# A four-layer graph network on one core: the last rounds of two stages written apart, first gathers without copied indices, paired scalings and re-queued loads

## Chip, cores and metric

The kernel runs on one core of one Trainium2 chip. The metric is device time in microseconds (us), lower is better. One execution was profiled by the hardware; its timeline gives the durations used below.

## What is computed

`x` holds 10000 nodes of 512 features; there are 5000 edges (`src`, `dst`, sorted by `dst`) with 128 attributes, one of 8 types and a weight each. Four layers follow each other, each as `x = x + layer(relu(layernorm(x)))`:

```python
# layer 0: edge MLP, mean over incoming edges, node MLP
e = relu(concat([h[src], edge_attr]) @ W1 + b1) @ W2 + b2
agg = segment_sum(e, dst) / max(count(dst), 1)
y = relu(concat([h, agg]) @ W3 + b3) @ W4 + b4
# layer 1: attention with 8 heads of 64
p = h @ W.T
s = leaky_relu(p[src].a_src + p[dst].a_dst, 0.2) * (1 + et_emb[type]) * weight
alpha = exp(s - segment_max(s)) / segment_sum(...)
y = layernorm(segment_sum(alpha * p[src], dst) + h) * gamma + beta
# layer 2: degree-normalised sum with self loops
y = relu(segment_sum(norm * (h @ W2.T + b)[row], col))
# layer 3: edge-weighted sum, then a linear map
y = (segment_sum((h @ Wg)[src] * weight, dst) + bg) @ Wf.T + bf
```

## The kernel before

The program is nine stages, each built by one function and run one after another; between two stages all engines meet at a barrier (L104). They are `prepare` (a), `layer0_edges` (b), `layer0_nodes` (c), `layer1_messages` (d), `layer1_sums` (e), `layer1_nodes` (n), `layer2_edges` (f), `layer2_nodes` (g) and `layer3_edges` (h); the letter is the prefix of the stage's buffers and semaphores. Inside a stage every engine has its own instruction list, written by hand, and semaphores order them. SyncE issues loads and stores, GpSimd issues gathers (indirect DMAs, one row per partition), ScalarE does norms and the first half of each split, VectorE statistics, the second half of splits and residuals, TensorE transposes and matmuls. Every fp32 product is three matmuls (`three`, L134 to L139: high x high, high x low, low x high), so each operand is split into a high part (ScalarE) and the rest (VectorE).

Nodes come in 80 tiles of 128, in groups of 4 tiles: 20 node groups (`NG`), taken two at a time in 10 rounds (`NR`). A group's 4 tiles sit in one partition-major block, so a group store is 128 partitions of 4 rows. Edges come in 40 tiles (`ET`) of 128 windows, 10 groups (`EG`), 5 rounds (`ER`).

What the change touches, stage by stage:

- **c, `layer0_nodes`** (from L944). TensorE and ScalarE run `Fori(0, NR)`, a loop in hardware, over rounds r. Each round also prepares round r + 1: ScalarE takes root and norms (`norm_rows`), TensorE transposes 8 chunks (`turn_rows`, L1235), two after each output product of the second group, ScalarE (L1085) and VectorE (L1135) split them. The last round does the same for a round 10 that no one uses, on group 0 and 1 loaded once more by SyncE (`load_round`). The result `x1` has 512 features and two columns for the next norm (1/std and -mean/std), stored by group (1028 KB) after the last statistics (L1187).
- **d, `layer1_messages`** (from L1296). SyncE loads the weight `W1T` (L1332, 1 MB) and two vectors under one semaphore. VectorE projects the weight on the vectors (`project`, L1444 and L1446) and then splits it. GpSimd gathers the rows of `src` and `dst` per group, first copying the index columns (`idx`) and waiting for the copy. Each group body also transposes, splits and norms parts of the next group; the last body does so for a group 10. `logits` (L1440) and `build` (match matrix, L1449) close a body.
- **n, `layer1_nodes`** (from L1761). For each group TensorE forms runs + residual in PSUM, VectorE takes statistics (L1896), weighs by gamma (L1906), GpSimd adds beta to the residual X (L1839), VectorE makes the output row and its sum (`add`, L1920) and, one group later, three small scalings (`scale3`, L1936 to L1941) that end the four extra columns of `x2`. Output `O` has two buffers. GpSimd clears gather buffers 1 and 2 (L1834) before gathering into them.
- **f, `layer2_edges`** (from L1967). While edge tiles run, SyncE's queue, which stores `T2` rows tile by tile, also loads layer 2's weights (L1997 to L2001, five loads at t = 4) and four groups of `x2` (L2014, 1032 KB each at t = 16, 20, 24, 28) for the next stage.
- **g, `layer2_nodes`** (from L2129). Groups in a ring. GpSimd copies a group's `slot2` columns to `idx` (L2211), waits, and issues 4 gathers (L2215). ScalarE norms rows into two buffers H (L2241), VectorE adds the gathered runs (`add_runs`, L2295), TensorE transposes (L2378), ScalarE and VectorE split (L2248, L2301). Before the loop, norms and additions of groups 0 and 1 stand ahead of the splits of group 0.

Of the kernel before, what the change touches and what calls it, by code (L numbers as in the profile page):

```python
# [10 lines left out]
ALU = mybir.AluOpType  # L11
# [932 lines left out]
def layer0_nodes(nc, core, a, keep, l0, T0, x1):  # L944
# [12 lines left out]
    stored = [sem("c_st0"), sem("c_st1")]  # L957
    TPR = 2 * (KF + KI)
    GT = 2 * GROUP

    with ExitStack() as st:
# [18 lines left out]
        with nc.Block() as block:  # L980
            @block.sync
            def _(sp):
# [83 lines left out]
            def _(act):  # L1066
# [30 lines left out]
                with act.Fori(0, NR) as r:  # L1097
                    for j in range(GROUP):
                        hidden(r, 0, Z_SLOT[j])
                    root(r)  # L1100
                    for j in range(GROUP):
                        hidden(r, 1, Z_SLOT[j])
                        if j:
                            norm_rows(r, 2 * j - 2)
                    norm_rows(r, 2 * GROUP - 2)
                    for j in range(GROUP):
                        turned_rows(r + 1, (2 * j, 2 * j + 1))
                        if j == 1:
                            root1(r, 0)
                    root1(r, 1)  # L1110

            @block.vector
            def _(dve):
# [76 lines left out]
                def round_(r, late, late_base):  # L1190
# [4 lines left out]
                    for j in range(GROUP):  # L1195
                        add_run(r, 1, j)
                        hidden(r, 0, Z_SLOT[j])
                        stats(r, late, 2 * j)
                    mean(r)
                    for j in range(GROUP):  # L1200
                        add_residual(r, 0, j)
                        if j == 0:
                            scale(r)
# [3 lines left out]
                    for j in range(GROUP):  # L1207
# [5 lines left out]
                        turned_rows(r + 1, (2 * j, 2 * j + 1))  # L1213
# [14 lines left out]
                round_(NR - 1, 16, 16)  # L1228

            @block.tensor  # L1230
            def _(pe):
# [49 lines left out]
                with pe.Fori(0, NR) as r:  # L1281
# [8 lines left out]
                    for j in range(GROUP):  # L1290
                        second(r, 1, j)
                        turn_rows(r + 1, (2 * j, 2 * j + 1))
# [3 lines left out]
def layer1_messages(nc, core, a, keep, x1, msg, logit, match):  # L1296

    sem = core.sem
    w_loaded, w_hi, w_lo, vec_step = sem("d_w"), sem("d_whi"), sem("d_wlo"), sem("d_vec")
# [10 lines left out]
    with ExitStack() as st:  # L1310
# [17 lines left out]

        with nc.Block() as block:
            @block.sync  # L1330
            def _(sp):
                sp.dma_start(Wraw[:, :, :], a["W1T"].rearrange("(k p) n -> p k n", p=P)).then_inc(w_loaded, 16)  # L1332
                for q, n in enumerate(("L1_gnn_a_src", "L1_gnn_a_dst")):
                    sp.dma_start(vec[:, q, :], a[n].rearrange("(o h) d -> o (h d)", o=1).broadcast_to([P, F])).then_inc(w_loaded, 16)

            @block.gpsimd
            def _(pool):
                def gather(g, b, before, turned):
# [6 lines left out]
                    pool.wait_ge(idx_staged, g * 2 + 2)  # L1345
                    pool.wait_ge(tp_ready, turned)
                    pool.sem_inc(go, 1)
                    for i in range(2 * GROUP):
                        pool.indirect_dma_start(X[:, b, i // GROUP, i % GROUP, :], None, x1[:, :],
                                                bass.IndirectOffsetOnAxis(idx[:, b, i:i + 1], 0),  # L1350
                                                bounds_check=ROWS_N - 1, oob_is_err=False).then_inc(x_loaded[b][i // GROUP], 16)

                gather(0, 0, 0, 0)
                with pool.Fori(0, ER) as r:
                    gather(r * 2 + 1, 1, r * 64, r * 16)
                    gather(r * 2 + 2, 0, r * 64 + 64, r * 16 + 8)
                for q in range(2):
                    pool.wait_ge(x_loaded[0][q], 64 * (ER + 1))
# [4 lines left out]
            def _(act):  # L1363
# [28 lines left out]
                with act.Fori(0, ER) as r:  # L1392
                    for b in range(2):
                        g = r * 2 + b
                        message(g, 0)
                        turned(g, b, 1, (0, 1), g)
                        loaded = r * 64 + 64 * (b + 1)
                        norm_rows(1 - b, 0, (0,), loaded)
                        message(g, 1)
                        norm_rows(1 - b, 0, (1,), loaded)  # L1400
                        turned(g, b, 1, (2,), g)
# [1446 lines left out]
```

## Time and profile before

| | value |
|---|---|
| median of 3 runs | 2707.0 us (2705.86 to 2707.11) |
| profiled execution, its own time | 2699.26 us |
| its span in the trace | 2697.4 us |
| TensorE busy | 2368.1 us, 88% |
| VectorE busy | 1533.6 us, 57% |
| ScalarE busy | 1083.5 us, 40% |
| GpSimd busy | 790.3 us, 29% |
| moved by DMA | 327.39 MB, mean 121 GB/s |

The busy shares are means over nine stages with different limits. Times in the trace count from the span's start. A line number in a row (L1920) is that of the kernel before; a row names the engine, the line, the instruction, what it writes and what it reads.

### The profile page before, as it was taken

What the parts mean: (1) busy time and instruction counts of PE and PEld (TensorE: products, weight loads), DVE (VectorE), ACT (ScalarE), POOL (GpSimd) and SP (SyncE); (2) the same over time, 40 slices, a digit from 0 to 9 for tenths busy, and PEclk for the clock granted to TensorE, in tenths of its full rate; (3) what the DMA queues carried; (4) which work ended last, traced back from release to release, by engine and by line L of the source; (5) the groups of instructions that cost most, each with busy time, mean ns of one, the idle gap of its engine ahead of it and who ended that gap; (6) DMA issues with size and microseconds to landing.
All of it is one profiled execution on the core that took longest, in us unless ns stands there. A gap on an engine that the chain in (4) does not pass through costs nothing. (4 is left out here: it accounts for less than half of the span.)

```text
span 2697.4 us, 39467 instructions
## 1 busy us (share of the span) xinstructions
PE 2368.1 (88%) x13379; PEld 2028.5 (75%) x13379; DVE 1533.6 (57%) x3090; ACT 1083.5 (40%) x1958; POOL 790.3 (29%) x682
## 2 busy tenths in 40 slices
PE   7889999999999899999999959977778267999666
PEld 7878898998888798999999948867333256777555
DVE  6733233232323566666666644459699666778654
ACT  2234333343433333333333336643577353333342
POOL 1001010100000111111111034425688335665575
PEclk9989999999999899999999979989899688999888
DMA  6101010100101323333333234343476584776553
GB/s 219 49 9 59 20 58 19 47 21 16 52 20 59 132 99 120 109 109 108 109 111 107 90 117 125 104 125 129 144 267 240 175 293 147 265 264 231 187 171 126
DMA packets 117806, 327.39 MB, mean 121 GB/s; under 512 B 24748, under 2 KB 38188, under 8 KB 99802
## 3 DMA queue, kind: packets, MB, share of 16 engines
q1 hardware_dynamic: 74098, 229.26, 23.4%
q0 software_dynamic: 42336, 97.19, 12.5%
q8 instruction: 38, 0.62, 0.1%
q14 instruction: 38, 0.31, 0.0%
q10 hardware_dynamic: 1296, 0.01, 0.0%
HBM read 244.82 MB, written 128.49 MB: 138 GB/s over the span
## 5 line engine op out<-in xcount | busy, mean ns | idle before, releaser
L137 PE MATMUL b_y_ps<-W23h,b_Rh 128*128 128x320 f32 x800 | 249.2, 311 | 0.0
L138 PE MATMUL b_y_ps<-W23l,b_Rh 128*128 128x320 f32 x800 | 246.0, 308 | 0.0
L139 PE MATMUL b_y_ps<-W23h,b_Rl 128*128 128x320 f32 x800 | 246.0, 308 | 0.0
L1055 POOL DMA_INDIRECT c_G<-T,c_idx x80 | 83.6, 1045 | 451.8 <-DVE c_U L1152 429.5
L137 PE MATMUL b_hid_ps<-b_hTh,W1h 128*128 128x512 f32 x500 | 200.0, 400 | 7.9 <-ACT b_Rh L668 7.9
L137 PE MATMUL c_u_ps<-W1h,c_hTh 128*128 128x320 f32 x640 | 201.1, 314 | 0.8 <-DVE c_U L1152 0.8
L139 PE MATMUL b_hid_ps<-b_hTh,W1l 128*128 128x512 f32 x500 | 198.7, 397 | 0.0
L138 PE MATMUL b_hid_ps<-b_hTl,W1h 128*128 128x512 f32 x500 | 198.7, 397 | 0.0
L138 PE MATMUL c_u_ps<-W1l,c_hTh 128*128 128x320 f32 x640 | 197.7, 309 | 0.0
L139 PE MATMUL c_u_ps<-W1h,c_hTl 128*128 128x320 f32 x640 | 197.7, 309 | 0.0
L766 DVE TENSOR_TENSOR b_Rl<-b_R,b_Rh 128x512 fp32r<-128x512 f32 x100 | 69.2, 692 | 224.1 <-ACT b_Rh L668 224.1
L608 POOL DMA_INDIRECT b_X<-in_x,b_idx x32 | 32.3, 1010 | 490.2 <-PE b_tp_ps L869 481.7
L137 PE MATMUL c_o_ps<-W1h,c_zh 128*128 128x512 f32 x400 | 163.2, 408 | 0.0
L1092 ACT ACTIVATE c_R<-c_tp_ps,c_b 128x512 f32<-128x512 f32 x100 | 69.0, 690 | 223.6 <-PE c_tp_ps L1235 223.6
L138 PE MATMUL c_o_ps<-W1l,c_zh 128*128 128x512 f32 x400 | 158.1, 395 | 0.0
L139 PE MATMUL c_o_ps<-W1h,c_zl 128*128 128x512 f32 x400 | 157.9, 395 | 0.0
L791 DVE TENSOR_TENSOR b_Yl<-b_y_ps,b_Yh 128x320 fp32r<-128x320 f32 x80 | 39.3, 491 | 202.9 <-ACT b_Yh L680 202.9
L138 PEld LDWEIGHTS b_y_ps<-W23l,b_Rh 128*128 128x128 f32 x800 | 150.1, 188 | 0.5
L137 PEld LDWEIGHTS b_y_ps<-W23h,b_Rh 128*128 128x128 f32 x800 | 150.0, 188 | 0.4
L139 PEld LDWEIGHTS b_y_ps<-W23h,b_Rl 128*128 128x128 f32 x800 | 149.9, 187 | 0.0
L667 ACT ACTIVATE b_R<-b_hid_ps,b 128x512 f32<-128x512 f32 x100 | 68.9, 689 | 181.2 <-PE b_hid_ps L139 170.7
L680 ACT CAST b_Yh<-b_y_ps 128x320 fp32r<-128x320 f32 x80 | 34.1, 427 | 249.4 <-PE b_y_ps L139 249.4
(418 smaller groups left out, 6919.9 us busy)
## 6 DMA issues: line engine op xcount, KB each, us to landing
b_X<-in_x SPq DMA_DIRECT2D x21, 1024.0 KB, 5.2
x<-n_O SPq DMA_DIRECT2D x20, 1032.0 KB, 4.4
g_X<-x SPq DMA_DIRECT2D x20, 1032.0 KB, 7.1
x<-c_XB SPq DMA_DIRECT2D x20, 1028.0 KB, 4.7
n_X<-x SPq DMA_DIRECT2D x20, 1028.0 KB, 6.0
c_XB<-in_x SPq DMA_DIRECT2D x19, 1024.0 KB, 5.4
x<-g_O SPq DMA_DIRECT2D x19, 1024.0 KB, 3.8
out<-g_B SPq DMA_DIRECT2D x19, 1024.0 KB, 4.9
```

Source lines behind the costliest of these rows:

```text
L137: pe.matmul(out, ah, bh, start=first, stop=False)
L138: pe.matmul(out, ah, bl, start=False, stop=False)
L139: return pe.matmul(out, al, bh, start=False, stop=last)
L608: pool.indirect_dma_start(X[:, i // GROUP, i % GROUP, :], None, a["x"][:, :], bass.IndirectOffsetOnAxis(idx[:, i:i + 1], 0), bounds_check= ...
L667: act.activation(R[:, :], hid[:, m % 2, :], ACT.Relu, bias=l0["b1"][:, m:m + 1]).then_inc(relu_ready, 1)
L680: act.copy(Yh[:, t % 2, h * HALF:(h + 1) * HALF], y[:, h, 0:HALF]).then_inc(y_hi, 1)
L766: dve.tensor_tensor(Rl[:, m, :], R[:, :], Rh[:, m, :].bitcast(F32), ALU.subtract).then_inc(hid_lo, 1)
L791: dve.tensor_tensor(Yl[:, t % 2, w], y[:, h, 0:HALF], Yh[:, t % 2, w].bitcast(F32), ALU.subtract).then_inc(y_out[h], 1)
L1055: pool.indirect_dma_start(G[:, i // GROUP, i % GROUP, :], None, T0[:, :], bass.IndirectOffsetOnAxis(idx[:, i:i + 1], 0), bounds_check=ROWS ...
L1092: act.activation(R[:, k % 2, :], tp[:, k % 2, :], ACT.Relu, bias=b3[:, c:c + 1]).then_inc(z_hi, 1)
```

## The change

In c and d the last round (c) and the last two group bodies (d) are written out after a loop that is one shorter, and leave out what they prepared for a following one; the dummy loads and the dummy gather go as well. c's last group is stored row by row, and the two columns in a store of their own. d waits for the weight and the vectors by two semaphores, VectorE splits before it projects, ScalarE norms before it copies the projection. First gathers in d and the first three in g take their indices straight from the kept columns. In n, `O` and its small tables have four buffers, `scale3` works on two groups at once, SyncE stores two groups together (the last two in pieces), VectorE clears the two gather buffers, and GpSimd's first add comes ahead of its third gather. In f the weight and `x2` loads are issued from ScalarE's queue. In g two rows of group 0's norms go to a free PSUM tile, and norms and additions of group 1 are put between the splits of group 0.

Its core (the loop bodies of d on TensorE, which are wrapped in the same way, the buffer indices `g % 2` that become `g % RO`, and some lines of context are left out):

```diff
--- before.py
+++ after.py
...
+                    if r < NR - 2:
                         sp.wait_ge(tp_ready, r * TPR + (TPR + 2 * KF))
                         load_round(r + 2)
-                    store(r, r * 2 + 1, 1)
+                    if r < NR - 1:
+                        store(r, r * 2 + 1, 1)
                     if r < NR - 2:
                         next_residual(r, 1)
                     elif r == NR - 2:
                         sp.wait_ge(stored[1], 16 * (NR - 1))
                         load_last(XB, 1, res_loaded)
+                for j in range(GROUP):
+                    sp.wait_ge(o_out, (NR - 1) * GT + (GROUP + j + 1 + 2))
+                    sp.dma_start(group_rows(x1, NG - 1, F)[:, j:j + 1, :], XB[:, 1, j:j + 1, 0:F]).then_inc(last_rows, 16)
+                sp.wait_ge(x1_ready, 2 * NR)
+                sp.dma_start(group_rows(x1, NG - 1, XV)[:, :, F:XV], XB[:, 1, :, F:XV]).then_inc(last_rows, 16)
                 for b in range(2):
-                    sp.wait_ge(stored[b], 16 * NR)
-                    sp.wait_ge(x_loaded[b], 16 * NR + 16 * b)
+                    sp.wait_ge(stored[b], 16 * (NR - b))
+                    sp.wait_ge(x_loaded[b], 16 * (NR - 1) + 16 * b)
+                sp.wait_ge(last_rows, 16 * (GROUP + 1))
...
-                with act.Fori(0, NR) as r:
+                def round_(r, following):
                     for j in range(GROUP):
                         hidden(r, 0, Z_SLOT[j])
-                    root(r)
+                    if following:
+                        root(r)
                     for j in range(GROUP):
                         hidden(r, 1, Z_SLOT[j])
-                        if j:
+                        if j and following:
                             norm_rows(r, 2 * j - 2)
-                    norm_rows(r, 2 * GROUP - 2)
-                    for j in range(GROUP):
-                        turned_rows(r + 1, (2 * j, 2 * j + 1))
+                    if following:
+                        norm_rows(r, 2 * GROUP - 2)
+                    for j in range(GROUP):
+                        if following:
+                            turned_rows(r + 1, (2 * j, 2 * j + 1))
                         if j == 1:
                             root1(r, 0)
                     root1(r, 1)
...
+                with act.Fori(0, NR - 1) as r:
+                    round_(r, True)
+                round_(NR - 1, False)
...
-                        turned_rows(r + 1, (2 * j, 2 * j + 1))
+                        if following:
+                            turned_rows(r + 1, (2 * j, 2 * j + 1))
...
-                round_(NR - 1, 16, 16)
+                round_(NR - 1, 16, 16, following=False)
...
+                        if following:
+                            turn_rows(r + 1, (2 * j, 2 * j + 1))
+
+                with pe.Fori(0, NR - 1) as r:
+                    round_(r, True)
+                round_(NR - 1, False)
...
+        def groups(engine, body):
+
+            with engine.Fori(0, ER - 1) as r:
+                for b in range(2):
+                    body(r, b, True)
+            body(ER - 1, 0, True)
+            body(ER - 1, 1, False)
...
-                gather(0, 0, 0, 0)
-                with pool.Fori(0, ER) as r:
+                    rows(b, lambda i: idx[:, b, i:i + 1])
+
+                rows(0, lambda i: keep[("src", "dst")[i // GROUP]][:, i % GROUP:i % GROUP + 1])
+                with pool.Fori(0, ER - 1) as r:
                     gather(r * 2 + 1, 1, r * 64, r * 16)
                     gather(r * 2 + 2, 0, r * 64 + 64, r * 16 + 8)
+                gather(EG - 1, 1, (ER - 1) * 64, (ER - 1) * 16)
...
-                split_on_act(act, Wraw, Wh[:, :, 0:F], w_loaded, 16 * 3, w_hi)
+                split_on_act(act, Wraw, Wh[:, :, 0:F], w_loaded, 16, w_hi)
+                norm_rows(0, 0, range(GROUP), 64)
                 split_on_act(act, projv[:, 0, :, :], Wh[:, :, F:F + HEADS], vec_step, 2, w_hi)
-                norm_rows(0, 0, range(GROUP), 64)
                 turned(0, 0, 0, range(KF), 0)
...
+                    message(g, 3)
+                    if following:
                         turned(g + 1, 1 - b, 0, (2, 3), g * 4)
                         norm_rows(1 - b, 1, range(GROUP), loaded)
...
-                dve.wait_ge(w_loaded, 16 * 3)
+                split_on_dve(dve, Wraw, Wh[:, :, 0:F], Wl[:, :, 0:F], w_hi, 1, w_lo)
+                dve.wait_ge(v_loaded, 16 * 2)
                 project(0)
-                split_on_dve(dve, Wraw, Wh[:, :, 0:F], Wl[:, :, 0:F], w_hi, 1, w_lo)
                 split_on_dve(dve, projv[:, 0, :, :], Wh[:, :, F:F + HEADS], Wl[:, :, F:F + HEADS], w_hi, 2, w_lo)
                 turned(0, 0, 0, range(KF))
...
+                    message(g, 2)
+                    if following:
                         turned(g + 1, 1 - b, 0, (0, 1))
-                        message(g, 3)
+                    else:
+                        build(g)
...
+                def last_store():
+
+                    g, b = NG - 1, (NG - 1) % RO
+                    sp.wait_ge(mean_ready, NG - 1)
+                    sp.dma_start(group_rows(x2, g - 1, F), O[:, b - 1, :, 0:F]).then_inc(last_rows, 16)
+                    for j in range(GROUP):
+                        sp.wait_ge(mean_ready, g + j + 1)
+                        sp.dma_start(group_rows(x2, g, F)[:, j:j + 1, :], O[:, b, j:j + 1, 0:F]).then_inc(last_rows, 16)
+                    sp.wait_ge(out_ready, NG // 2)
+                    for i in (g - 1, g):
+                        sp.dma_start(group_rows(x2, i, XW)[:, :, F:XW], O[:, i % RO, :, F:XW]).then_inc(last_rows, 16)
 
                 for b in range(RX):
                     sp.sem_inc(x_loaded[b], 16)
-                for g in range(NG):
-                    if g:
-                        store(g - 1)
+                for g in range(NG - 1):
+                    if g % 2 and g >= 3:
+                        store(g - 3)
+                        store(g - 2)
                     if g + RX < NG:
                         sp.wait_ge(summed, g + 1)
                         load(g + RX)
-                store(NG - 1)
-                for b in range(2):
-                    sp.wait_ge(stored[b], 16 * (NG // 2))
+                store(NG - 4)
+                store(NG - 3)
+                last_store()
+                for b in range(RO):
+                    sp.wait_ge(stored[b], 16 * (NG // RO - b // 2))
+                sp.wait_ge(last_rows, 16 * (GROUP + 3))
...
                 gather(0)
-                for g in range(1, RG):
-                    pool.memset(G[g][:, :, :], 0.0).then_inc(init[g], 1)
-                    gather(g)
+                gather(1)
                 for g in range(NG):
                     pool.wait_ge(h_ready, GROUP * g + GROUP)
                     pool.sem_inc(go, 1)
                     pool.tensor_tensor(X[:, g % RX, :, 0:F], X[:, g % RX, :, 0:F], over(beta[:, :].unsqueeze(1), [P, GROUP, F]),
                                        ALU.add).then_inc(res_ready, 1)
+                    if g == 0:
+                        gather(2)
                     if g + RG < NG:
...
+                def scale3(q):
+
+                    b = 2 * (q % 2)
+                    out = O[:, b:b + 2, :, :]
+                    dve.wait_ge(o_std, 2 * q + 2)
+                    dve.reciprocal(inv3[:, b:b + 2, :], std3[:, b:b + 2, :]).then_inc(o_step, 1)
+                    dve.wait_ge(o_step, 2 * q + 1)
+                    dve.tensor_tensor(out[:, :, :, F + 2:F + 3], inv3[:, b:b + 2, :].unsqueeze(3),
+                                      keep["dis"][:, 2 * GROUP * q:2 * GROUP * (q + 1)].rearrange("p (b j) -> p b j", b=2).unsqueeze(3),
+                                      ALU.mult).then_inc(o_step, 1)
+                    dve.wait_ge(o_step, 2 * q + 2)
+                    dve.wait_ge(dis_ready, 2 * q + 2)
+                    dve.tensor_tensor(out[:, :, :, F + 3:XW], minus[:, b:b + 2, :].unsqueeze(3), out[:, :, :, F + 2:F + 3],
                                       ALU.mult).then_inc(out_ready, 1)
...
+                for b in range(1, RG):
+                    dve.memset(G[b][:, :, :], 0.0).then_inc(init[b], 1)
                 for g in range(NG):
                     stats2(g)
                     weigh(g)
-                    if g:
-                        scale3(g - 1)
+                    if g % 2 == 0 and g:
+                        scale3(g // 2 - 1)
                     add(g)
-                scale3(NG - 1)
+                scale3(NG // 2 - 1)
...
-                    if t == GROUP:
-                        load_weights(sp)
-                    elif t % GROUP == 0 and 0 < t // GROUP - 3 <= RX:
-                        g = t // GROUP - 4
-                        sp.dma_start(ahead["X"][:, g, :, :], group_rows(x2, g, XW)).then_inc(next_loaded, 16)
...
+                    if t == GROUP:
+                        load_weights(act)
+                    elif t % GROUP == 0 and 0 < t // GROUP - 3 <= RX:
+                        g = t // GROUP - 4
+                        act.dma_start(ahead["X"][:, g, :, :], group_rows(x2, g, XW)).then_inc(next_loaded, 16)
...
+        def normed(it, u, j):
+
+            early = isinstance(it, int) and it == 0 and u == 0 and j >= 2
+            return o[:, j, :] if early else H[:, j % 2, :]
...
+                    first = isinstance(it, int) and it == 0 and u < 3
+                    if not first:
+                        pool.tensor_copy(idx[:, b, :], keep["slot2"][:, bass.ds(g * GROUP, GROUP)]).then_inc(idx_staged, 1)
+                        pool.wait_ge(idx_staged, g - 2)
+                        pool.sem_inc(go, 1)
+                    for j in range(GROUP):
+                        at = keep["slot2"][:, u * GROUP + j:u * GROUP + j + 1] if first else idx[:, b, j:j + 1]
                         pool.indirect_dma_start(G[:, b, j, :], None, T2[:, :],
...
-                for u in range(2):
-                    norm_rows(0, u, range(GROUP))
+                norm_rows(0, 0, range(GROUP))
                 for c in range(KF):
                     turned(0, 0, c)
+                    if c == 1:
+                        norm_rows(0, 1, (0, 1))
+                norm_rows(0, 1, (2, 3))
                 groups(act, body)
...
-                    norms(0, u)
-                    add_runs(0, u, range(GROUP))
+                norms(0, 0)
+                add_runs(0, 0, range(GROUP))
                 for c in range(KF):
                     turned(0, 0, c)
+                    if c == 1:
+                        norms(0, 1)
+                        add_runs(0, 1, (0, 1))
+                add_runs(0, 1, (2, 3))
                 groups(dve, body)
```

## Rows read from the trace of the kernel before

**Rows 1.** Busy time of each engine in four stretches: start:end, length, PE to POOL.

```profile
1600.00:1794.00 194.00, 188.85 (x1432) 166.48 (x1431) 84.86 (x158) 117.62 (x210) 83.02 (x96) 0.98 0.41 108
...
1932.00:2078.00 146.00, 116.77 (x240) 47.82 (x240) 138.35 (x381) 115.37 (x294) 129.47 (x77) 0.93 0.75 264
...
2145.00:2205.00 60.00, 38.00 (x216) 32.66 (x213) 37.19 (x63) 36.89 (x58) 30.80 (x28) 0.77 1.00 338
...
2250.00:2500.00 250.00, 240.97 (x1171) 192.97 (x1170) 199.19 (x345) 91.21 (x145) 150.06 (x98) 1.00 0.65 242
```

**Rows 2.** Timeline, TensorE, last round of c: start, duration, engine, line, work.

```profile
1562.46 1.03 PE L1235 MATMUL c_tp_ps<-ident,b_X 128*128 128x128 f32 x8
...
1563.26 0.48 PE L137 MATMUL c_o_ps<-W1h,c_zh 128*128 128x512 f32 x1
```

**Rows 3.** Timeline, end of c (VectorE) and first load issue of d (SyncE).

```profile
1572.59 1.27 DVE L1135 TENSOR_TENSOR c_hTl<-c_tp_ps,c_hTh 128x512 fp32r<-128x512 f32 x2
...
1580.83 0.40 SPq L1332 DMA_DIRECT2D msg<-in_W1T  x1
```

**Rows 4.** DMA issues: count, KB of each, median us from issue to landing.

```profile
c_b<-in_L_gnn_b SPq DMA_DIRECT2D x1, 2.5 KB, 2.1
...
x<-c_XB SPq DMA_DIRECT2D x20, 1028.0 KB, 4.7
...
c_XB<-in_x SPq DMA_DIRECT2D x19, 1024.0 KB, 5.4
...
g_X<-x SPq DMA_DIRECT2D x20, 1032.0 KB, 7.1
```

**Rows 5.** Timeline, start of d, ScalarE and VectorE; idle time before, in brackets.

```profile
1588.24 1.90 ACT L126 CAST d_Wh<-msg 128x2048 fp32r<-128x2048 f32 x1 [12.92 <-DMA msg<-in_L_gnn_a_dst]
...
1592.77 2.28 DVE L131 TENSOR_TENSOR d_Wl<-msg,d_Wh 128x2048 fp32r<-128x2048 f32 x1
...
1597.20 0.59 ACT L1379 CAST d_hTh<-d_tp_ps 128x512 fp32r<-128x512 f32 x1 [1.26 <-PE d_tp_ps L1487]
```

**Rows 6.** Timeline, end of d, TensorE, ScalarE and VectorE.

```profile
1794.96 0.41 PE L1527 MATMUL d_dot_ps<-ident,d_flat 8*128 8x8 f32 x4
...
1795.59 2.93 ACT L1368 ACTIVATE d_X<-d_X 128x512 f32<-128x512 f32 x4
...
1797.01 0.22 DVE L1440 TENSOR_TENSOR logit<-d_dots,fac 128x32 f32 x1 [0.15 <-DVE d_dots L1437]
```

**Rows 7.** Timeline, start of n, GpSimd and VectorE.

```profile
1906.34 1.82 POOL L1834 MEMSET n_G<- 128x2048 f32 x1
...
1909.03 1.02 POOL L1828 DMA_INDIRECT n_G<-T,slot  x1 [0.87 <-POOL n_G L1834]
...
1912.10 0.70 DVE L1896 BATCH_NORM_STATS2 nz_raw<-n_z_ps 128x6 f32<-128x512 f32 x1 [14.39 <-PE n_z_ps L1963]
...
1925.90 0.75 DVE L1920 SCALAR_TENSOR_TENSOR n_O<-n_W,nz_rstd,n_X 128x512 f32<-128x512 f32 x1 [4.07 <-POOL n_X L1839]
```

**Rows 8.** Timeline, end of n, GpSimd and VectorE.

```profile
2082.80 12.42 POOL L1839 TENSOR_TENSOR n_X<-n_X,n_beta 128x2048 f32<-128x2048 f32 x3
...
2084.44 2.73 DVE L1906 SCALAR_TENSOR_TENSOR n_W<-n_z_ps,nz_mv,n_gamma 128x512 f32<-128x512 f32 x4
...
2087.28 7.97 DVE L1938 TENSOR_TENSOR n_O<-n_inv,dis 128x4 f32<-128x4 f32 x1
```

**Rows 9.** Timeline, start of g, GpSimd, VectorE and ScalarE.

```profile
2223.04 0.18 POOL L2211 COPY g_idx<-slot 128x4 int32<-128x4 int32 x1 [17.48 <-POOLq L104]
...
2224.12 1.04 POOL L2215 DMA_INDIRECT g_G<-T,g_idx  x1 [0.89 <-POOL g_idx L2211]
...
2232.77 1.45 DVE L2295 SCALAR_TENSOR_TENSOR g_A<-g_G,dish,g_H_ps 128x512 f32<-128x512 f32 x2 [0.19 <-ACT g_H_ps L2241]
...
2238.10 1.48 ACT L2241 ACTIVATE g_H_ps<-g_X,g_sc 128x512 f32<-128x512 f32 x2 [2.29 <-DVE g_A L2295]
...
2239.53 1.05 ACT L2248 CAST g_hTh<-g_tp_ps 128x512 fp32r<-128x512 f32 x2
```

More of the change, by code:

```diff
@@ L1459, in _, with body @@
                 split_on_dve(dve, projv[:, 1, :, :], Ah[:, :, :], Al[:, :, :], w_hi, 3, w_lo)
-                with dve.Fori(0, ER) as r:
-                    for b in range(2):
-                        g = r * 2 + b
-                        message(g, 0)
-                        turned(g, b, 1, (0, 1))
-                        message(g, 1)
-                        turned(g, b, 1, (2, 3))
-                        message(g, 2)
+                def body(r, b, following):
+                    g = r * 2 + b
+                    message(g, 0)
+                    turned(g, b, 1, (0, 1))
+                    message(g, 1)
+                    turned(g, b, 1, (2, 3))
+                    message(g, 2)
+                    if following:
                         turned(g + 1, 1 - b, 0, (0, 1))
-                        message(g, 3)
+                    else:
+                        build(g)
+                    message(g, 3)
+                    if following:
                         turned(g + 1, 1 - b, 0, (2, 3))
-                        logits(g)
+                    logits(g)
+                    if following:
                         build(g)
+                groups(dve, body)
             @block.tensor
@@ L1504, in _, with body @@
                 pe.wait_ge(w_lo, 2)
-                with pe.Fori(0, ER) as r:
-                    for b in range(2):
-                        g = r * 2 + b
-                        message(g, b, 0)
-                        turn(g, b, 1, (0, 1))
-                        message(g, b, 1)
-                        turn(g, b, 1, (2, 3))
-                        message(g, b, 2)
-                        pe.wait_ge(tp_free, g * 8 + (8 + 2))
-                        pe.wait_ge(flat_out, g)
-                        pe.wait_ge(w_lo, 3)
-                        for c in range(KF):
-                            mm = three(pe, proj[0:HEADS, :], (Ah[:, c, :], Al[:, c, :]), (hTh[:, 2, c, :], hTl[:, 2, c, :]),
-                                       c == 0, c == KF - 1)
-                        mm.then_inc(flat_ready, 1)
+                def body(r, b, following):
+                    g = r * 2 + b
+                    message(g, b, 0)
+                    turn(g, b, 1, (0, 1))
+                    message(g, b, 1)
+                    turn(g, b, 1, (2, 3))
+                    message(g, b, 2)
+                    pe.wait_ge(tp_free, g * 8 + (8 + 2))
+                    pe.wait_ge(flat_out, g)
+                    pe.wait_ge(w_lo, 3)
+                    for c in range(KF):
+                        mm = three(pe, proj[0:HEADS, :], (Ah[:, c, :], Al[:, c, :]), (hTh[:, 2, c, :], hTl[:, 2, c, :]),
+                                   c == 0, c == KF - 1)
+                    mm.then_inc(flat_ready, 1)
+                    if following:
@@ L1528, in _ @@
-                        mm.then_inc(dot_ready, 1)
+                    pe.wait_ge(flat_out, g + 1)
+                    pe.wait_ge(dot_read, g)
+                    pe.sem_inc(go_pe, 1)
+                    for j in range(GROUP):
+                        mm = pe.transpose(dotv[:, j, :], flat[:, j * P:(j + 1) * P], keep["ident"][0:HEADS, 0:HEADS])
+                    mm.then_inc(dot_ready, 1)
+                groups(pe, body)
 def head_matrix(dve, keep, heads):
@@ L1771, in layer1_nodes @@
     o_squared, o_std, o_step, dis_ready, out_ready = (sem("no_" + n) for n in ("squared", "std", "step", "dis", "out"))
-    stored = [sem("n_st0"), sem("n_st1")]
+    stored = [sem(f"n_st{b}") for b in range(RO)]
+    last_rows = sem("n_lastrows")
     with ExitStack() as st:
```

131 lines of the change are left out of this document (61 added, 70 removed).

## The prediction, made before the change was run

> **What bounds the kernel now.** I read the page first: TensorE is busy 88% of the span, but that is a mean over nine stages, and every engine meets at a barrier between two stages. So I read the windows of the stages that the change touches, then the first and last ten microseconds of each in the timeline. The middles are bound by one resource each [rows 1]: stage d (attention messages) by TensorE, 188.85 of 194 us; stage n (attention nodes) by VectorE, 138.35 of 146, with GpSimd close, 129.47; stage f (layer 2 edges) by the transfers, whose share is 1.00 while no engine passes 38 of 60; stage g (layer 2 nodes) by TensorE, 240.97 of 250. Almost none of the change is in these middles: it lies at the edges of stages, where one chain runs and the rest wait. Therefore I price each edge by itself; the barrier passes an edge's gain to the end in full, and a gain at the start of d, n or g lasts to that stage's end because the bounding engine then has work all the time.
>
> **Part by part.**
>
> *End of c (layer 0 nodes).* The old last round prepares a round 10 that does not exist. Eight dummy transposes hold TensorE from 1562.46 to 1563.26, 0.80 us [rows 2]; four such pairs stand behind the four last products, and the last pair lies after all products, so three are ahead of the end: 3 x 0.80 = 2.4. VectorE's dummy splits, 1.27 for a pair [rows 3], stand once more between the last product and the last row statistics: 2.4 + 1.27 = 3.7, of which I take 3.6. Then the last store. Before, it carried 1028 KB and landed 4.7 us after issue [rows 4]; now the rows leave as they are ready and what stays behind the statistics is 512 pieces of 8 bytes. The trace has no such write. The nearest row is the load of 640 pieces of 4 bytes, 2.1 us [rows 4]; if it were like that the gain is 2.6, if small writes are as slow as a whole store it is 0. I take the middle, 1.3, as a read is not a write. The two dummy loads that SyncE drops are waited for only before the stage ends, and they landed long before. Term: **-4.9**, bounds -3.6 to -6.2.
>
> *Start of d.* The weights are issued at 1580.83 [rows 3], and ScalarE's split starts at 1588.24, 7.4 later, when all three loads are in [rows 5]. VectorE's projection then takes 4.53 (1588.24 to 1592.77), its split 2.28, and ScalarE turns the first rows at 1597.20, 16.4 after issue. After: the split waits for the weights alone. A 1 MB load lands in 5.4 or 7.1 us elsewhere [rows 4]; I take 6.2. Then 1.90 on ScalarE, 2.28 and 4.53 on VectorE, and about 0.4 for the copy and the handover: 6.2 + 1.90 + 2.28 + 4.53 + 0.4 = 15.3. ScalarE's norms, which stood behind the projection, now run under it. **-1.1**, bounds -0.2 (7.1) to -1.9 (5.4). GpSimd's first index copies go too, but the gathered rows are not what is waited for. The dropped last dummy gather is off the path.
>
> *End of d.* What ends last is ScalarE's norm of a group 10 that does not exist: 1795.59 + 2.93 = 1798.52 [rows 6]. Without it the end is VectorE's last logits, 1797.01 + 0.22 = 1797.23 before, and these move up too: two dummy transpose pairs (0.80 each, as in rows 2) go from ahead of the last dot products, which then end at 1794.96 + 0.41 - 1.6 = 1793.8, and with VectorE's dummy split gone the logits need some 0.3 of handover and 0.8 for their last instructions: about 1794.8. **-3.7**; at least -1.3 (the logits stay where they were). The match matrix that the last group now builds ahead of its last message runs while VectorE waits for TensorE.
>
> *Stage n.* GpSimd cleared two buffers before it gathered into them, 1.82 and a 0.87 wait each [rows 7]: 5.4 us. They are now VectorE's, which sits idle 14.39 until 1912.10 [rows 7], so they are hidden; without that cover they would cost 3.6. GpSimd's first add is moved ahead of the third gather. VectorE waits 4.07 for that add before its first output at 1925.90 [rows 7]; that wait goes, and GpSimd's whole chain is some 5 us earlier, so that neither of the two nearly full engines keeps the old delay: -5.0. Ten groups' scalings fall away: three instructions of some 0.17 each ten times is 5 us of VectorE, but it shares the pace with GpSimd, which gets nothing cheaper; I take -0.8, bounds 0 to -2.4.
> The end has a catch. When gathers are over, GpSimd runs its last three adds without a gap, 2082.80 + 12.42 = 2095.22, and a 4-column VectorE instruction started at 2087.28 takes 7.97, until 2095.25 [rows 8]: it stood still until GpSimd was done. Another VectorE instruction, whose big operand comes from PSUM, ran under the same adds at 2.73 for four [rows 8]. The changed kernel has no scaling at this place (group 17 is odd); the next one there is the first output row (0.75 in rows 7), which reads two operands in SBUF. I hold that it stands still in the same place, so nothing is won by it beyond the two that have gone (about 1.0). The Trainium skill ("SBUF — State Buffer", section "Who interferes with whom") says that a VectorE instruction with two SBUF inputs and a GpSimd one that reads SBUF exclude each other, the later one fully; the row of 7.97 agrees, and by that rule this term stays as it is, without it stage n would gain some 8 us more.
> The tail: the last big store (4.7 by the like of it) becomes two of 512 pieces of 16 bytes (2.1 and one more issue of 0.4, by the rows used above): between 0 and -2.2, I take -1.0. Stage n: -5.0 - 0.8 - 1.0 - 1.0 = **-7.8**, bounds -5.0 to -10, or -16 without the standstill.
>
> *Stage f.* Nine loads are issued by ScalarE and no longer by SyncE. At 0.40 each (SyncE's 1 MB weight load in rows 3) this is 3.6 us of ScalarE, which is idle 60 - 36.89 = 23 us of that stretch [rows 1]: hidden. The bytes are the same and the transfers are the bound (share 1.00): **0**. Uncovered it is +3.6; if SyncE's issuing had held its stores, -3.6. The Trainium skill ("DMA: Bandwidth & Descriptors", "Issuing engines are not separate DMA queues") states that all issuers share the same 16 engines and only the issuing time is saved; by that too the term is 0.
>
> *Start of g.* A group's index copy and the wait on it cost 0.18 + 0.89 = 1.07 us before its gather [rows 9]: group 0's runs come 1.1 earlier, group 1's 2.1. VectorE's second pair of additions for group 0 (2232.77, 1.45) waited for ScalarE's norms by 0.19; these now go to PSUM early. So group 0 is complete at 2232.77 + 1.45 - 1.07 - 0.19 = 2233.0. Before, ScalarE's casts of its turned chunks stood behind all norms of group 1, whose last (2238.10, 1.48) waited for group 1's additions, and came at 2239.53 [rows 9]. After, they need only the transposes, about 0.5: 2233.5, so 6.0 earlier. But a norm pair (1.48) now stands before chunk 2, and an addition pair (1.45) before its split; the products on chunks 0 and 1 cover most of it. **-5.0**, bounds -3.1 (nothing covered) to -6.0.
>
> Sum: -4.9 - 1.1 - 3.7 - 7.8 + 0 - 5.0 = **-22.5**. The profiled execution took 2699.3 (span 2697.4), so 2676.8; the runs' median, 2707.0, lies 7.7 above it, so 2684.5.
>
> **Rivals.**
> *No standstill in n.* If the output instruction (which adds a sum as it goes) isn't held as the tensor-tensor one was, n gains another 8: -30.5, 2676.5. For it: in the old trace this instruction never ran beside an add. Against: its two SBUF operands.
> *Edges give less.* The small-piece stores take as long as the big ones, the weights land at 7.1, VectorE and GpSimd keep pace as before, group 1's norms are not covered, and ScalarE's issues are not either: -3.6 - 0.2 - 1.3 - 5.0 - 3.1 + 3.6 = -9.6, so 2697; half-way from the forecast to it, 2691, is the likelier form.
> *The other side: issuing holds ScalarE.* If a load issued by ScalarE keeps it until the data has landed, four loads of 7.1 and the 1 MB of weights (7.1 too) are 35.5 us on ScalarE in stage f. Its 23 idle us cover at most that much; but VectorE and TensorE wait for it in turn, so little of the idle may serve. In full: -22.5 + 35.5 = +13, 2720. It decides for slower once 28 of the 35.5 are uncovered. Against: SyncE issues one such load in 0.40 and goes on.
> *The last rounds were hidden anyway.* Then nothing moves, 2707. Against: in d the dummy norm ends later than the last useful work [rows 6].
>
> **How the numbers follow.** Forecast 0.55; no standstill 0.20; less 0.18; no effect 0.04; ScalarE held 0.03. A measurement of this kernel can tell about 0.2%, 5.4 us, from no change: faster means below 2701.6. Faster 0.55 + 0.20 + 0.18 = 0.93, same 0.04, slower 0.03. The range takes the strong ends (-30.5 and some 3.5 of c, d and g: 2673) and the weak ones to 2695.
>
> **What would show it.** The last output product of c follows its predecessor without transposes, and d's first issue comes about 5 us earlier; d ends with logits, not norms; n's first output has no wait for GpSimd; one VectorE output row of group 17 lasts some 8 us (if all last 0.75, the first rival); f is as long as before and ScalarE's issues take 0.4 each; g's first product starts 5 us sooner after the barrier. It is wrong if a stage's middle changes its pace: n's period between groups, or f's length by more than 4.

## The result, and the profile after

The changed kernel takes 2682.28 us (median of 4 runs, 2679.54 to 2684.97) against 2706.43: ratio 0.9915, interval 0.9904 to 0.9927, so 24 us or 0.85% faster. The forecast was 2684.5 with a range of 2673 to 2695. A second comparison gave 0.9923 (0.9910 to 0.9937), 2685.81 us.

The profiled execution has a span of 2683.2 us, 14.2 less than that of before, while the medians differ by 24. So one pair of traces is not enough to check the terms. Stages that no edit touches (a, b, e, h) came out 3.8 us longer in the first trace of after, and the profiled execution of before (2699.26) lay below its other runs (2705.86 to 2707.11). The experiments left 14 traces, and every barrier (L104) can be read in each. The table sets the traces that hold a stage's edit against those that don't; for n the runs with a held-back add are left out, for f those that move half of the loads.

```
stage  without the edit: mean (traces, range)   with it                            difference  forecast
c      660.6 (7, 659.9 to 661.4)                655.8 (7, 654.7 to 656.6)            -4.8        -4.9
d      219.4 (7, 218.5 to 220.0)                213.9 (7, 212.7 to 214.7)            -5.6        -4.8
n      225.2 (6, 224.3 to 224.7, one 228.3)     218.6 (5, 218.0 to 219.1)            -6.6        -7.8
f       99.9 (7,  97.5 to 103.1)                 98.0 (5,  96.6 to  99.3)            -1.9         0
g      297.3 (7, 295.3 to 298.5)                292.7 (7, 291.3 to 293.6)            -4.5        -5.0
sum                                                                                 -23.4       -22.5
```

With the median of n's six (224.7) its difference is -6.1 and the sum -22.9. The medians of the two comparisons differ by 24.2 and 20.1. In f the two ranges overlap; in the other stages they don't.

The end of c in the trace after, VectorE's last statistics and SyncE's first issue of d (start, duration, engine, line):

```profile
1576.52 0.17 DVE L1203 SCALAR_TENSOR_TENSOR c_XB<-c_mv,c_XB 128x4 f32<-128x4 f32 x1
...
1580.31 0.41 SPq L1365 DMA_DIRECT2D msg<-in_W1T  x1
```

From the start of the last statistics to the barrier it is 3.7 us where it was 5.2. The store that stands between is now the two columns; the view of DMA issues has it, and the two like it at the end of n (count, KB, us to landing):

```profile
x<-n_O SPq DMA_DIRECT2D x2, 8.0 KB, 2.3
...
x<-c_XB SPq DMA_DIRECT2D x1, 4.0 KB, 2.5
```

512 pieces of 8 bytes land in 2.5 us, near the 2.1 of the 4-byte load [rows 4]. The store that they replace is the last one of before (DMA issues from 1570 to 1581):

```profile
x<-c_XB SPq DMA_DIRECT2D x1, 1028.0 KB, 3.9
```

It landed in 3.9 us; the 4.7 of the prediction is a median over 20 stores, half of which took 5.5 to 9.5. Start and end of d, ScalarE, VectorE and TensorE (the bracket is the idle time before):

```profile
1586.76 1.90 ACT L126 CAST d_Wh<-msg 128x2048 fp32r<-128x2048 f32 x1 [10.49 <-DMA msg<-in_W1T]
...
1588.69 2.29 DVE L131 TENSOR_TENSOR d_Wl<-msg,d_Wh 128x2048 fp32r<-128x2048 f32 x1 [12.00 <-ACT d_Wh L126]
...
1591.15 2.93 ACT L1405 ACTIVATE d_X<-d_X 128x512 f32<-128x512 f32 x4 [2.50 <-DMA d_X<-x,src]
...
1595.66 1.07 ACT L1416 CAST d_hTh<-d_tp_ps 128x512 fp32r<-128x512 f32 x2
...
1792.58 0.41 PE L1578 MATMUL d_dot_ps<-ident,d_flat 8*128 8x8 f32 x4
...
1793.67 0.22 DVE L1484 TENSOR_TENSOR logit<-d_dots,fac 128x32 f32<-128x32 f32 x1
...
1794.75 1.28 ACT L1651 ACT_TABLE_LOAD   x1 [1.69 <-PEq L104]
```

The weights alone are in 6.45 us after issue (1580.31 to 1586.76), and ScalarE casts the first transposed rows after 15.35, where it was 16.4 [rows 5]. ScalarE's norms wait 2.50 for gathered rows, but stay under VectorE's projection. At the end the logits are last, and the next stage follows 0.9 after them; the norms of a group that does not exist [rows 6] are gone. The start and the end of n, GpSimd and VectorE:

```profile
1896.59 1.76 DVE L2017 MEMSET n_G<- 128x2048 f32 x1 [3.30 <-PEq L104]
...
1907.18 4.18 POOL L1906 TENSOR_TENSOR n_X<-n_X,n_beta 128x2048 f32<-128x2048 f32 x1
...
1916.54 0.75 DVE L1989 SCALAR_TENSOR_TENSOR n_O<-n_W,nz_rstd,n_X 128x512 f32<-128x512 f32 x1
...
2074.91 12.40 POOL L1906 TENSOR_TENSOR n_X<-n_X,n_beta 128x2048 f32<-128x2048 f32 x3
...
2079.28 8.60 DVE L1989 SCALAR_TENSOR_TENSOR n_O<-n_W,nz_rstd,n_X 128x512 f32<-128x512 f32 x1 [0.20 <-POOL n_X L1906]
```

The first output no longer waits 4.07 for GpSimd [rows 7]. At the end the standstill is where it was [rows 8], now on the output row: 8.60 us where a like row takes 0.75, until 2087.88, shortly after GpSimd's three adds end (2074.91 + 12.40 = 2087.31). The start of g:

```profile
2214.15 1.00 POOL L2297 DMA_INDIRECT g_G<-T,slot  x1 [16.64 <-POOLq L104]
...
2222.49 1.40 DVE L2379 SCALAR_TENSOR_TENSOR g_A<-g_G,dish,g_o_ps 128x512 f32<-128x512 f32 x2
...
2225.09 0.59 ACT L2330 CAST g_hTh<-g_tp_ps 128x512 fp32r<-128x512 f32 x1 [8.54 <-PE g_tp_ps L2466]
...
2228.14 0.78 PE L137 MATMUL g_o_ps<-g_Wh,g_hTh 128*128 128x512 f32 x1
```

Gathers start 0.8 after the barrier (2213.35), without copies, and the first product 14.8 after it; it was 20.1.

### The profile page after: what moved, and what is told of

The parts are those of the page before. It is cut to its first block and busy times, and to the rows that moved or that the text cites. A ratio compares the mean times of both kernels' runs of the same rounds, so it can differ in the third digit from the quotient of the medians.

```text
span 2683.2 us, 39090 instructions
## 1 busy us (share of the span) xinstructions
PE 2366.9 (88%) x13331; PEld 2026.0 (76%) x13331; DVE 1523.1 (57%) x3032; ACT 1065.8 (40%) x1929; POOL 779.1 (29%) x665
## 3 DMA queue, kind: packets, MB, share of 16 engines
q0 software_dynamic: 41696, 95.08, 11.7%
```

## The experiments

Each result is given as the ratio to the kernel before, with its 95% interval. Two theories stood at first: the terms are as forecast and the rest is drift between executions, or code that no edit touches got slower for some reason in the code. Later experiments ask for the standstill in n, the pace of n's middle, and the gain in f.

**Both kernels again.** No edit.

> The kernel before, unchanged, for a second trace of it. The touched stages of the two traces differ by 18.0 us together (c -4.5, d -4.1, n -5.7, f +0.8, g -4.6) while the medians differ by 24.2; the stages that no edit touches (a, b, e, h) came out 3.8 us longer in the trace of the changed kernel. Theory A (drift): lengths of untouched stages move by a few us from run to run; then this trace gives a and b within 4 us of either trace, and c, d, n, f, g within 1 us of the first trace. Theory B (the code itself): the changed kernel's a and b are longer for a reason in the code; then a and b here equal the first trace (145.9 and 774.4) within 0.5.

> The changed kernel, unchanged, for a second trace and on the same chip as the trace of before. Theory A: ratio 0.991, touched stages as in its first trace within 1 us each (sum -18 to -23 against before), a and b different from the first trace. Theory B: a and b again 147.1 and 777.3, and the ratio 0.991 has to come from somewhere else.

Before again: 0.9997 (0.9988 to 1.0006), span 2704.1. After again: 0.9923 (0.9910 to 0.9937). Stages a and b took 146.4 and 777.1 in the trace of before and 148.1 and 775.6 in that of after; over all traces b lies between 774.3 and 777.3 with either code: drift, and up to 3 us in that stage. For a that is less clear: it took 145.5 to 147.9 in the eight traces of before and its single edits and 146.7 to 148.4 in the six of after and its variants, so that up to 1 us for a reason in the code is not excluded. The touched stages of after repeat within 0.8. Those of before do not: c, d and g came out 1.0 to 1.1 longer and f 2.4, where at most 1 was expected.

**Stage n alone.**

> Of the change, stage n alone. By the trace of the changed kernel: n 5.7 shorter (start -5.0, middle +2.0, between the standstill and the last scaling -1.7, tail -1.0), 2701 by the medians. By the prediction's term: -7.8, 2698.7. If the middle is slower by chance alone, GpSimd's 17 adds and 65 gathers of the middle need again some 151.3 us and not 152.8.

0.9975 (0.9965 to 0.9985), -6.8 us by the ratio; n took 218.0. The parts, by GpSimd's second and eighteenth add, from the stage's start, in the first traces of before and after: 31.1 to 26.1 is -5.0 at the start; from the one to the other 151.3 to 152.8, +1.5 in the middle; from there to the end 42.3 to 40.1, -2.2. With n alone the middle is 152.0. The view of lines tells what sets it. GpSimd between these two adds, before, after and with n alone (count, busy us, mean ns, idle before):

```profile
L1828 POOL DMA_INDIRECT n_G<-T,slot x65 | 67.9, 1044 | 17.5 <-issue 17.3 <-PE n_z_ps L1963 0.2
```

```profile
L1897 POOL DMA_INDIRECT n_G<-T,slot x65 | 69.3, 1067 | 17.5 <-issue 15.8 <-PE n_z_ps L2037 0.9 <-ACT n_H L1928 0.8
```

```profile
L1844 POOL DMA_INDIRECT n_G<-T,slot x65 | 68.6, 1056 | 17.4 <-issue 15.9 <-ACT n_H L1875 0.9 <-PE n_z_ps L1984 0.6
```

Adds (71.1) and idle time are the same in all three; the gathers take 1.4 and 0.7 longer, as much as the middle is. Adds, gathers and the gaps of 0.3 between gathers, in which GpSimd waits for nothing that the profile shows, fill the middle: GpSimd is the pace, and what VectorE saves by paired scalings is worth nothing there. VectorE now waits for the add, which in this window of before it never did (after; us in total, times, longest):

```profile
DVE n_O L1989 <- POOL n_X L1906: 4.4, 8, 1.1
```

Why the gathers take longer can be read in the traces: some of them are caught by an output row of VectorE, which reads two operands in SBUF. One group of before, then one of after, the gather and the row that runs when it begins:

```profile
1994.11 1.10 POOL L1828 DMA_INDIRECT n_G<-T,slot  x1 [0.30 <-issue]
1993.58 0.75 DVE L1920 SCALAR_TENSOR_TENSOR n_O<-n_W,nz_rstd,n_X 128x512 f32<-128x512 f32 x1 [0.20 <-DVE nz_rstd L1912]
```

```profile
1975.97 1.35 POOL L1897 DMA_INDIRECT n_G<-T,slot  x1 [0.30 <-issue]
1975.70 0.75 DVE L1989 SCALAR_TENSOR_TENSOR n_O<-n_W,nz_rstd,n_X 128x512 f32<-128x512 f32 x1
```

In before the row has 0.22 us left when the gather begins, in after 0.48. Of the 1120 gathers of stage n in the 14 traces 182 take over 1.09, and each of them begins while such a row has 0.22 to 0.63 left and takes 0.87 to 0.90 more than that rest; none of the others takes over 1.09. Of the 64 gathers between the two adds 14 are caught in before, for 1.13 us on the mean, 10 in after for 1.38, and 9 with n alone for 1.30. Read so, the standstill works in both directions, and the edits in n lengthened the pace by moving VectorE's rows against the gathers. This rests on the traces alone, as no run moves just the rows.

**GpSimd's last two adds held back.**

```diff
                     pool.wait_ge(h_ready, GROUP * g + GROUP)
+                    if g >= NG - 2:
+                        pool.wait_ge(summed, g)
                     pool.sem_inc(go, 1)
```

> The changed kernel with one wait more: GpSimd's adds of groups 18 and 19 start only after VectorE has written the outputs of groups 17 and 18, so that they run beside VectorE's statistics and weighing (PSUM operands). If the 8.60 us output row of group 17 is a standstill behind those adds, it takes 0.75 again and the kernel gains 7 to 8 us against the changed one (about 2675). Rival: the output row was slow for another reason (its own data, or the store that waits), then it stays at some 8 us and nothing is gained; or the later adds are themselves waited for, then a part comes back as a wait of VectorE for GpSimd ahead of groups 18 and 19.

0.9883 (0.9868 to 0.9898), 2675.25 us, 10.6 below the changed kernel of the same comparison; n took 210.8 instead of 219.1, which is 8.3 of it. GpSimd and then VectorE:

```profile
2072.40 4.18 POOL L1908 TENSOR_TENSOR n_X<-n_X,n_beta 128x2048 f32<-128x2048 f32 x1
2079.68 4.17 POOL L1908 TENSOR_TENSOR n_X<-n_X,n_beta 128x2048 f32<-128x2048 f32 x1 [3.09 <-DVEq L2000]
2089.16 4.16 POOL L1908 TENSOR_TENSOR n_X<-n_X,n_beta 128x2048 f32<-128x2048 f32 x1 [5.31 <-issue]
```

```profile
2076.67 0.75 DVE L1991 SCALAR_TENSOR_TENSOR n_O<-n_W,nz_rstd,n_X 128x512 f32<-128x512 f32 x1 [0.50 <-POOL n_X L1908]
...
2079.68 2.49 DVE L1967 BATCH_NORM_STATS2 nz_raw<-n_z_ps 128x6 f32<-128x512 f32 x4
...
2082.61 2.73 DVE L1977 SCALAR_TENSOR_TENSOR n_W<-n_z_ps,nz_mv,n_gamma 128x512 f32<-128x512 f32 x4
...
2086.15 0.75 DVE L1991 SCALAR_TENSOR_TENSOR n_O<-n_W,nz_rstd,n_X 128x512 f32<-128x512 f32 x1 [0.20 <-DVE nz_rstd L1983]
```

The row of group 17 takes 0.75, and the held adds run beside statistics and weighing at their usual length (4.17), done at 2083.85, before group 18's output at 2086.15. The standstill was on the path with its whole price, and a wait is what removes it.

**The same wait in the kernel before.**

> The kernel before with nothing changed but the wait that holds back GpSimd's adds of groups 18 and 19. There a 4-column scaling stood still for 7.97 us in the same place. If the standstill is on the path there too, stage n takes 224.7 - 7.8 = 217 and the median falls by 7 to 8 (2698 by this comparison's kernel before at some 2705), and the scaling takes 0.17. Rival: the standstill in the kernel before was hidden by something that comes in its place (the output row of group 17 is held by its own wait on GpSimd); then n stays above 221.

0.9973 (0.9962 to 0.9983); n took 216.9, 7.8 less, and the scaling 0.17:

```profile
2089.16 0.17 DVE L1940 TENSOR_TENSOR n_O<-n_inv,dis 128x4 f32<-128x4 f32 x1
```

So the change had left this in place rather than brought it.

**Stages c, d, f and g alone.**

> Of the change, stage c alone. By the prediction's term -4.9 (three dummy transpose insertions and the split -3.6, the smaller last store -1.3); by the first trace of the changed kernel -4.5. If the last round was hidden anyway: 0.

> Of the change, stage d alone. By the prediction's term -4.8 (start -1.1, end -3.7); by the first trace of the changed kernel -4.1, as its middle was 0.6 longer. If that was drift, the middle here is as long as in the kernel before; if the loop written out costs something, the middle is longer again by 0.5 or more.

> Of the change, stage f alone: nine loads issued by ScalarE. Prediction 0 (bounds -3.6 to +3.6); first trace of the changed kernel +0.8. If a load held ScalarE until it landed: up to +35.

> Of the change, stage g alone. Prediction -5.0 (bounds -3.1 to -6.0); first trace of the changed kernel -4.6. If the later products had waited for group 1's norms, the gain at the first product would be given back before the loop.

c: 0.9993 (0.9984 to 1.0002). Its trace has c at 654.7, a gain of 6, but n at 228.3, 3.6 longer with n's code unchanged: its 64 gathers between the two adds took 1100 ns on the mean, 70.4 us instead of 66.9. Here 16 of them are caught by output rows, for 1.34 us on the mean, against 14 for 1.13 in before; what moved the rows in this build is open. c's own term is read from the seven traces. d: 0.9968 (0.9955 to 0.9980), its stage 212.7; from the first message product to the last dot product it took 193.3 against 194.9 to 196.3 without the edit, so the loop written out costs nothing that shows. f: 0.9988 (0.9979 to 0.9998), its stage 96.6. g: 0.9979 (0.9970 to 0.9988), its stage 293.6, the first product 15.3 after the barrier. By the ratios the five single edits give -1.9, -8.7, -6.8, -3.2 and -5.7 (c, d, n, f, g), -26.3 together, with several us of uncertainty.

**Which loads of f matter.** Where SyncE issues the loads VectorE often waits longer for stores of T2 rows, which free its buffers. The row is in the waits of VectorE (us in total, times, longest); before, g alone, after, f alone:

```profile
DVE f_T L2072 <- DMA T<-f_T: 10.4, 9, 3.3
```

```profile
DVE f_T L2072 <- DMA T<-f_T: 19.8, 9, 4.6
```

```profile
DVE f_T L2146 <- DMA T<-f_T: 8.9, 11, 2.0
```

```profile
DVE f_T L2072 <- DMA T<-f_T: 8.5, 14, 1.8
```

The x2 loads were put back on SyncE's queue, the weight loads left with ScalarE; then the reverse:

```diff
                 for t in range(ET):
+                    if t % GROUP == 0 and 0 < t // GROUP - 3 <= RX:
+                        g = t // GROUP - 4
+                        sp.dma_start(ahead["X"][:, g, :, :], group_rows(x2, g, XW)).then_inc(next_loaded, 16)
                     sp.wait_ge(t_out, t + 1 + RS)
```

> The changed kernel with stage f's four x2 loads back on SyncE's queue, the weight loads still on ScalarE's. Stage f took 97.5 to 103.1 us where SyncE issued all nine loads (six traces) and 96.6 to 98.4 where ScalarE did (four), and VectorE waited 10.4 to 19.8 us for stores of T2 rows against 6.4 to 12.9. Theory A: the x2 loads stand ahead of T2 stores in SyncE's queue; then f is 98 to 103 again, with 10 us or more of waiting for stores, single waits over 3. Theory B: the weights did it; then f stays at 96.6 to 98.4. Theory C: chance; either.

> The changed kernel with stage f's five weight loads back on SyncE's queue, the x2 loads still on ScalarE's. Theory A (the x2 loads ahead of stores cost the time): f 96.6 to 98.4. Theory B (the weights): f 98 to 103. In either, the effect on the median is 2 to 3 us at most, near what five rounds can tell.

0.9919 (0.9905 to 0.9932) and 0.9920 (0.9907 to 0.9934), f at 97.8 and 98.4. Neither half alone brings the long stage back, and the waits for stores were 8.4 (longest 2.6) and 14.8 (longest 2.6). Theory A fails for the x2 loads; B is not shown either, as 98.4 lies on its edge. With all nine loads on SyncE the longest single wait was 3.3 to 5.3 in seven traces, with all nine on ScalarE 1.8 to 3.1 in five: that is shown. Over all 14 traces f goes with the sum of these waits: 96.6 to 98.3 in the five with less than 11 us of them, 98.0 to 100.3 in the five with 11 to 15, 99.4 to 103.1 in the four with more than 16. That is an association, as no run changes the waits alone. SyncE's issues are a rival: the nine took 0.46 to 1.14 us in its queue for the weights and 0.43 to 0.49 for x2, 5.5 in all (trace of before), during which SyncE issues no store. Whether these issues or the transfers ahead of the stores cost the time, and which loads it takes, stays open.

**Stores of n one at a time**, with the held-back adds:

```diff
-                    if g % 2 and g >= 3:
-                        store(g - 3)
-                        store(g - 2)
+                    if g >= 3:
+                        store(g - 3)
```

> The changed kernel with GpSimd's last two adds held back (as in the run before with this wait) and, besides, SyncE's stores of stage n issued one group at a time and not two together. Theory A: the two 1 MB stores in a row stretch GpSimd's gather issues (1.06 against 1.045 us on the mean) and so its pace, which bounds the middle; then the mean is 1.045 again, the 16 periods from its second to its eighteenth add take 151.3 and not 152.8, and stage n is about 1.5 shorter than 210.8. Theory B: the paired stores are not the reason (the gathers meet other transfers anyway); then the mean stays at 1.055 to 1.06 and n at 210 to 211.

0.9879 (0.9864 to 0.9894), 2671.83 us, the fastest version tried; by the intervals not told from the one with paired stores. n took 210.0, the 65 gathers 68.6 us and the middle 152.0. The paired stores gave 68.6 with n alone and 69.1 to 69.3 in both traces of after; so the pairing is not shown to be the cause. The 0.7 that stays over the kernel before comes with caught gathers again: 9 between the two adds, for 1.31 on the mean.

## Why the prediction came out, step by step

- **c, -4.9; measured -4.8.** The last statistics start 3.3 earlier (655.4 to 652.1 after the stage's start, means of seven traces), forecast 3.6; the tail is 1.5 shorter, forecast 1.3. That size was luck: it is half of 4.7 - 2.1, and both of these were off. The store replaced took 3.9 and the new one 2.5, so that the whole difference is 1.4.
- **d, -4.8; measured -5.6.** The first message product comes 1.4 earlier (19.7 to 18.3), forecast 1.1. From there to the last dot product it is 2.0 shorter (two dummy transpose pairs, counted as 1.6), and from the dots to the barrier 2.2 (4.1 to 1.9), forecast 3.7 - 1.6 = 2.1. Drift in the middle is as large as what is left.
- **n, -7.8; measured -6.1 to -6.6.** The start's -5.0 came as forecast. The standstill was forecast in its place and at some 8 us, and the rival without it (2676.5) fell, though not on the time alone, as the range holds both; the Trainium skill's rule ("SBUF — State Buffer", section "Who interferes with whom") agrees with the 8.60, and with 0.75 once the two engines were kept apart; in the trace the row waited, besides, through the add that started after it came. The end's two terms, -1.0 and -1.0, measured -2.2. The term that was wrong is the pace: "-0.8, bounds 0 to -2.4" for the paired scalings. The middle became 0.7 to 1.6 longer (151.3 in before, 152.0 to 152.9 in the seven traces with n's edits), outside these bounds, and a change of pace in n's middle is what the prediction had named as a sign of being wrong. GpSimd sets the pace, the gathers that VectorE's rows catch got longer, and VectorE's savings turned into waits for GpSimd. The windows before the change [rows 1] show VectorE busier, 138 to 129, but GpSimd's gaps of 0.3 between gathers belong to its row and should have been read with it: an add of 4.18, four gathers of 1.044 and the gaps (17.5 us over 16 groups, 1.09) are 9.45 us a group, and 16 of them 151.2, which is the whole middle.
- **f, 0; measured -1.9** (alone -3.2, interval -5.7 to -0.5), inside the bounds of 3.6 either way. "The bytes are the same and the transfers are the bound" left the gain at nothing, although the loads shared SyncE's queue with the stores that free VectorE's buffers; only the bound of -3.6 allowed for it, at 0.40 an issue where they took up to 1.14. VectorE's longest waits for a store became shorter. Why f gains is not settled beyond that. ScalarE's issues took 0.33 to 0.73 each and f did not get longer, so the rival in which they hold ScalarE fell.
- **g, -5.0; measured -4.5.** The first product comes 5.0 earlier (19.9 to 14.9, means of seven); what follows is 0.5 longer, within the scatter of the traces (275.3 to 278.6 without the edit). Two sizes inside were off against each other: in the first pair of traces ScalarE's first cast comes 5.2 earlier after the barrier (16.9 to 11.7) and not 6.0, as the first gather starts 0.7 earlier and not 1.1, and 1.2 and not 0.5 lie between the additions and the cast; the 1.0 that was to be given back by group 1's norms does not show at the first product.

The sum was right to within a microsecond or two because a gain too much in n (1.2 to 1.7) and one too little in f (1.9) are of a size; that is luck, as are the sizes inside c and g. The 7.7 us between the profiled execution and the median, which the forecast carried over, did not stay: the first profiled execution of after, 2684.97, is the slowest of its four runs. What the terms measured is therefore taken from the lengths between barriers and not from two executions.

## What to carry to other kernels

Price the first and last microseconds of a stage by themselves: work for a round that doesn't come, a first copy, a store that carries what was ready long ago. Read a stage's pace from the engine whose gaps can't be filled, not from the one with the largest busy share; savings on the other are waits. And look for one long instruction among short ones of its kind: here one wait on GpSimd took 7.8 to 8.3 us from n, a third of the 23.4 of all other edits together.

## What was not expected of the hardware

Eight-byte pieces are cheap to store when they are few: 512 of them landed in 2.5 us, against 3.9 for the store of 1028 KB that they replaced. The same stage with the same code lies apart from trace to trace, b by 3 us and f by 5.6. A VectorE output row that came while GpSimd's adds ran back to back was not let in between two of them: it waited for the rest of the add that ran and for the whole next one, 8.60 us instead of 0.75. The other way round, a gather that begins while such a row runs takes longer by about the rest of the row, 1.09 to 1.53 us instead of 1.00 to 1.05; in one build with n's code unchanged this was worth 3.6 us of the stage. A profile pair that differs by 14 us can belong to medians that differ by 24.
